# Inverse norms of a whole head pair at once, on four column tiles, in a fused FFT-attention and FFN kernel

## What was changed

- The squares of a set's four blocks are kept together (`SQS`, 2048 tokens). `norm` runs once for a set: four matmuls in a row, each with 32 of the columns of `BONES` as its weights (16 for each head) and placed on one of four column tiles of 128x32, so that the sums of block b come out on partitions 32b to 32b+31 of one bank.
- `invert` runs Ln and Exp once for a set. The result is stored to DRAM (`inv_d`, 128 KB) and loaded back in two DMAs that spread one row of each head and block over that head's 64 partitions (`INVB`, 512 KB in all). `normalize` multiplies the whole set at once, a slot later.
- Blocks 1 and 3 of `XT` are loaded in four parts rather than eight; during sets 0 and 1 there are no norms between the matmuls, one `center` comes behind the evacuation rather than ahead of it, and two folds come later.
- The output projection begins with parts 0 to 13 on all eight banks (two whole token tiles, 112 matmuls) rather than five (70 matmuls); the load of the last quarter of the output weights is issued behind the last set's way by DRAM.

```diff
+    SQS = [VH[:, 4 * 2048:5 * 2048], WK[:, 33792:35840]]
+    INVP = [VH[:, 7 * 2048:7 * 2048 + 512], WK[:, 39424:39936]]
+    INVB = [VH[:, 6 * 2048:7 * 2048], WK[:, 37376:39424]]
...
-    NPART = [8, 8, 8, 8]
+    NPART = [8, 4, 8, 4]
...
+    def norm(s):
+        pe.wait(t_bones, bank_free[7], *[sq_tok[i] for i in last_slots(s)])
+        for b in range(4):
+            def mm(e, b=b):
+                return e.matmul(PS[32 * b:32 * b + 32, 7 * 512:8 * 512], BONES[:, 48:80],
+                                SQS[own(s)][:, b * 512:(b + 1) * 512], start=True, stop=True,
+                                tile_position=(0, 32 * b))
...
+    def invert(s):
+        act.wait(norm_tok[own(s)])
+        bank_free[7] = act.mark(lambda e: e.activation(LNT, bank(7), AF.Ln))
         act.drain()
+        act.wait(inv_landed.get(s - 1) if s > 1 else None)
+        inv_tok[s] = act.mark(lambda e: e.activation(INVP[own(s)], LNT, AF.Exp, scale=-0.5))
+        sp.wait(inv_tok[s])
+        sp.wait(l_inv_out[own(s)].start(sp, inv_d.ap()[s], INVP[own(s)]))
+        sp.wait(inv_free[own(s)])
+        rows = inv_d.ap()[s].rearrange("(b a r) n -> a r b n", b=4, a=2)
+        for a in range(2):
+            inv_landed[s] = l_inv[own(s)].start(
+                sp, INVB[own(s)][64 * a:64 * a + 64, :].rearrange("p (b n) -> p b n", b=4),
+                rows[a, 0:1].broadcast_to([64, 4, 512]))
+
+    def normalize(s):
+        t = spec(s).rearrange("p (r t) -> p r t", r=2)
+        inv = INVB[own(s)][:, None, :].broadcast_to([128, 2, 2048])
+        dve.wait(inv_landed[s])
+        inv_free[own(s)] = dve.mark(lambda e: e.tensor_mul(t, t, inv))
         dve.drain()
...
-        lag = 3 if b == 0 else 1
+        lag = {0: 3, 3: 2}.get(b, 1)
...
+        evacuate(i0)
+        square(i0)
         if b == 1:
             center(("w", 2, 0))
-        evacuate(i0)
-        square(i0)
...
-        fills.append((24, lambda: (norm(i - 1), invert(i - 1))))
-        normalize(i - 2)
-        queue_pieces(i - 2)
+        if b == 0:
+            fills.append((14, lambda: (norm(s - 1), invert(s - 1))))
         project(i, whole, fills)
+        if i == 8:
+            normalize(0)
+            queue_pieces(0)
+        if b == 1:
+            normalize(s - 1)
+            queue_pieces(s - 1)
...
     out_mm(0, 0, early)
-    norm(last)
-    invert(last)
-    normalize(last)
-    queue_pieces(last)
+    norm(NSET - 1)
+    invert(NSET - 1)
+    wo_load(3)
+    normalize(NSET - 1)
+    queue_pieces(NSET - 1)
     while pieces:
         long_piece()
-    for t, nn in ((0, 1), (0, 2), (1, 0), (0, 3)):
+    for t, nn in ((0, 1), (0, 2), (1, 0), (1, 1), (1, 2), (0, 3), (1, 3)):
         out_mm(t, nn, early)
...
         if t == 1:
-            out_mm(1, 0, late)
-            out_mm(1, 1, every)
-            out_mm(1, 2, every)
-            out_mm(1, 3, every)
+            for nn in range(4):
+                out_mm(1, nn, late)
```

More of the change, by code:

```diff
@@ L123, in build_nc @@
     wos_d = nc.dram_tensor("wos", [128, 4 * 8192], BF16, kind="Internal")
+    inv_d = nc.dram_tensor("invs", [NSET, 128, 512], BF16, kind="Internal")
     out_d = nc.dram_tensor("out", [S, D], F32, kind="ExternalOutput")
@@ L144, in build_nc @@
     KC = WK[:, 28672:32768]
[L145 to L148, removed]
+    SQ2 = WK[:, 32768:33792]
+    LNT = WKF[:, 17920:18432]
+    SQS = [VH[:, 4 * 2048:5 * 2048], WK[:, 33792:35840]]
+    INVP = [VH[:, 7 * 2048:7 * 2048 + 512], WK[:, 39424:39936]]
+    INVB = [VH[:, 6 * 2048:7 * 2048], WK[:, 37376:39424]]
     T1A = VH[:, 14 * 2048:16 * 2048]
@@ L390, in evacuate, with own @@
         bank_free[bk] = bank_free[bk + 1] = evac_tok[i]
+    def own(s):
+        return 0 if s == 0 else 1
     def square(i):
@@ L394, in square @@
         src = spec(s).rearrange("p (r t) -> p r t", r=2)[:, :, b * 512:(b + 1) * 512]
-        sq = SQ2[i % 2]
-        dve.wait(evac_tok[i], norm_tok[i % 2])
-        dve.do(lambda e: e.tensor_mul(sq.rearrange("p (r t) -> p r t", r=2), src, src))
+        dve.wait(evac_tok[i], norm_tok[own(s)])
+        dve.do(lambda e: e.tensor_mul(SQ2.rearrange("p (r t) -> p r t", r=2), src, src))
         dve.drain()
-        sq_tok[i] = dve.mark(lambda e: e.tensor_add(SQS[i % 2], sq[:, 0:512], sq[:, 512:1024]))
@@ L401, in norm @@
[L401 to L405, removed]
-    inv_tok = {}
[L409 to L413, removed]
-        act.drain()
-        act.wait(inv_free[i % 2])
-        inv_tok[i] = act.mark(lambda e: e.activation(INV[i % 2], LNT[i % 2], AF.Exp, scale=-0.5))
@@ L418, in normalize @@
[L418 to L423, removed]
+        sq_tok[i] = dve.mark(lambda e: e.tensor_add(SQS[own(s)][:, b * 512:(b + 1) * 512],
+                                                    SQ2[:, 0:512], SQ2[:, 512:1024]))
+        dve.drain()
@@ new lines, in last_slots @@
+    def last_slots(s):
+        return [i for i, (q, _) in enumerate(slots) if q == s]
+    def norm(s):
[5 more added lines that the diff above has]
+                                tile_position=(0, 32 * b))
+            if b == 3:
+                norm_tok[own(s)] = pe.mark(mm)
+            else:
+                pe.do(mm)
@@ new lines, in build_nc @@
+    inv_tok = {}
+    l_inv_out = [Landing(nc, "inv_out%d" % i) for i in range(2)]
+    l_inv = [Landing(nc, "inv%d" % i) for i in range(2)]
+    inv_landed = {}
+    def invert(s):
+        act.wait(norm_tok[own(s)])
+        bank_free[7] = act.mark(lambda e: e.activation(LNT, bank(7), AF.Ln))
+        act.drain()
+        act.wait(inv_landed.get(s - 1) if s > 1 else None)
[8 more added lines that the diff above has]
+                rows[a, 0:1].broadcast_to([64, 4, 512]))
@@ L460, in build_nc, with queue_pieces @@
     pieces = []
[L462 to L470, removed]
+    def queue_pieces(s):
+        p = s // 2
+        if s % 2 == 0:
+            pieces.extend([[(scan, p, 0)], [(scan, p, 1)]])
+        else:
+            pieces.extend([[(product, p, 0), (product, p, 1)], [(product, p, 2), (product, p, 3)]])
     def long_piece():
@@ L491, in build_nc @@
     xt_load(3)
-    sp.wait(xt_landed[0][-1])
+    sp.wait(xt_landed[3][-1])
     t_sgn = l_const[2].start(sp, SGN, sgn_d.ap())
@@ L519, in build_nc @@
             part(i0, k)
-            if b == 2 and k < 2:
-                for g in (2 * k, 2 * k + 1):
+            if b == 2 and 2 <= k < 4:
+                for g in (2 * k - 4, 2 * k - 3):
                     fold_w(("w", 2, 0), g, both(g))
-                if k == 1:
+                if k == 3:
                     raw_load(("w", 3, 0))
@@ L527, in build_nc @@
                     fold_w(first[3], g, both(g))
[L528 to L531, removed]
             if k >= lag:
                 part(i1, k - lag)
[L534 to L537, removed]
             if b == 3 and 2 <= k < 4:
@@ L551, in build_nc @@
         if b == 3:
+            norm(0)
+            invert(0)
             center(("w", 3, 0))
-            norm(i0)
-            invert(i0)
     whole = [(r, c) for r in range(2) for c in range(NCH)]
@@ L597, in build_nc @@
     square(last)
-    normalize(last - 1)
     l_wo = [Landing(nc, "wo%d" % i) for i in range(4)]
@@ L604, in build_nc, with wo_load @@
         sp.wait(*pair)
-    for nn in range(4):
+    def wo_load(nn):
         sp.wait(block_last[nn])
@@ L608, in build_nc @@
                                         wos_d.ap()[:, nn * 8192:(nn + 1) * 8192]))
+    for nn in range(3):
+        wo_load(nn)
     l_x = [Landing(nc, "x%d" % i) for i in range(2)]
@@ L726, in build_nc @@
     out_mm(0, 0, early)
-    norm(last)
-    invert(last)
-    normalize(last)
-    queue_pieces(last)
+    norm(NSET - 1)
[3 more added lines that the diff above has]
+    queue_pieces(NSET - 1)
     while pieces:
         long_piece()
-    for t, nn in ((0, 1), (0, 2), (1, 0), (0, 3)):
+    for t, nn in ((0, 1), (0, 2), (1, 0), (1, 1), (1, 2), (0, 3), (1, 3)):
         out_mm(t, nn, early)
-    pool.wait(norm_tok[0], norm_tok[1], inv_tok[last])
+    pool.wait(norm_tok[1], inv_tok[NSET - 1])
     x_load(0)
```

## What the kernel has to compute

```
h = layernorm(x)
q, kv = h @ W_q.T, h @ W_kv.T            # 16 heads of 128
qf, kvf = fft(q), fft(kv)                # over the 128 of a head
qf, kvf = qf / |qf|_2, kvf / |kvf|_2     # one norm for each token and head
v = ifft(qf * cumsum(kvf, tokens)).real
x = x + layernorm(v @ W_o.T)
h = layernorm(x)
y = h @ W.T + b + top-2 gated LoRA of 8 experts, rank 16
x = x + layernorm(y)
```

## Where the time went without the edit

| what | before |
| --- | --- |
| time, median of 3 runs | 1064.87 us (1007.44 to 1100.63) |
| profiled execution: its own time, its span | 1006.4 us, 1004.7 us |
| granted TensorE clock, all cores | 0.996 to 0.998 |
| PE busy | 970.1 us (97%) |
| DVE, ACT, POOL busy | 591.5, 340.1, 62.0 us |
| median landing of a 2048 KB load of `wos` into `XT` | 9.5 us |
| median landing of a 256 KB store into `wos` | 8.6 us |
| landing of the 32 KB constants, loaded first | 1.7 and 2.9 us |

### One profiled run, no edit

How to read it: one execution, slowest core, us unless ns; L and a number is a source line. 1 busy time by engine, 2 the same in 40 slices (tenths; PEclk the granted TensorE clock), 3 DMA queues, 4 the chain that set the end, 5 groups by cost and what they waited for, 6 DMA issues and landing times.

```text
span 1004.7 us, 13984 instructions; the slowest of 8 cores (1001.6 to 1004.7 us)
## 1 busy us (share of the span) xinstructions
PE 970.1 (97%) x4989; PEld 467.9 (47%) x5089; DVE 591.5 (59%) x856; ACT 340.1 (34%) x570; POOL 62.0 (6%) x118
## 2 busy tenths in 40 slices
PE   3989999999999999999999999999999999999996
PEld 2444444444444444444444444444444444444443
DVE  3135755445554466545468777667766656656566
ACT  5145766766667745565330000000000000000001
POOL 8000000000000000000001000000000000000000
PEclk9999999999999999999999999999999999999998
DMA  9997555565566222211089988888696334243232
GB/s 130 158 167 118 85 84 105 105 109 88 86 118 105 64 43 42 43 23 21 1 286 180 172 160 160 146 147 155 132 158 194 96 94 126 64 127 98 91 105 84
DMA packets 67540, 112.23 MB, mean 112 GB/s; under 512 B 37392, under 2 KB 45840, under 8 KB 64912
## 3 DMA queue, kind: packets, MB, share of 16 engines
q0 software_dynamic: 16416, 51.42, 34.6%
q1 hardware_dynamic: 51056, 59.91, 20.6%
HBM read 120.79 MB, written 33.55 MB: 154 GB/s over the span
## 4 chain that ended last, share of the span: by engine, by line
PE 95%; DMA 2%; issue 1%; ACT 0%; POOL 0%; DVE 0%; DVEq 0%; ACTq 0%; POOLq 0%
PE PS L365 43%; PE PS L644 22%; PE PS L831 21%; PE PS L299 3%; DMA XT<-xt 2%; PE PS L783 2%; PE PS L838 1%; PE PS L323 1%; PE PS L404 1%; PE PS L879 0%; POOL WK L98 0%; POOL XT L98 0%; ACT WK L389 0%; ACT XT L911 0%; PE PS L814 0%
## 5 line engine op out<-in xcount | busy, mean ns | idle before, releaser
L365 PE MATMUL PS<-XT,WK 128*128 128x512 bf16 x1999 | 476.9, 379 | 6.0 <-ACT WK L389 2.7
L365 PEld LDWEIGHTS PS<-XT,WK 128*128 128x128 bf16 x2048 | 195.6, 98 | 220.3 <-issue 6.1
L644 PE MATMUL PS<-XT,VH 128*128 128x512 bf16 x1004 | 220.3, 379 | 1.1
L831 PE MATMUL PS<-WK,VH 128*128 128x512 bf16 x808 | 185.6, 379 | 0.6
L644 PEld LDWEIGHTS PS<-XT,VH 128*128 128x128 bf16 x1024 | 100.2, 98 | 120.8
L397 DVE TENSOR_TENSOR WK<-WK 128x1024 bf16<-128x1024 bf16 x60 | 41.5, 692 | 148.3 <-ACT WK L389 147.7
L831 PEld LDWEIGHTS PS<-WK,VH 128*128 128x128 bf16 x819 | 78.9, 98 | 91.0
L656 ACT ACTIVATE SM<-SM 128x1 f32<-128x1 f32 x48 | 14.2, 295 | 260.7 <-DVE SM L692 107.7
L281 ACT ACTIVATE WK<-PS 128x512 bf16<-128x512 f32 x116 | 68.0, 591 | 56.5 <-PE PS L299 55.1
L389 ACT ACTIVATE WK<-PS 128x1024 bf16<-128x1024 f32 x60 | 61.3, 1023 | 32.1 <-PE PS L365 28.5
L847 DVE TENSOR_TENSOR XT<-PS,XT 128x1024 f32<-128x1024 f32 x31 | 37.9, 1223 | 51.8 <-PE PS L814 47.9
(11 more groups left out here) (83 smaller groups left out, 622.9 us busy)
## 6 DMA issues: line engine op xcount, KB each, us to landing
out<-XT SPq DMA_DIRECT2D x15, 1024.0 KB, 5.4
WK<-wkv POOLq DMA_DIRECT2D x16, 512.0 KB, 6.4
WK<-wq POOLq DMA_DIRECT2D x16, 512.0 KB, 6.6
XT<-xt POOLq DMA_DIRECT2D x32, 256.0 KB, 37.5
WK<-wot POOLq DMA_DIRECT2D x16, 512.0 KB, 8.4
wos<-VH SPq DMA_DIRECT2D x32, 256.0 KB, 8.6
XT<-wos SPq DMA_DIRECT2D x4, 2048.0 KB, 9.5
WK<-x POOLq DMA_DIRECT2D x16, 512.0 KB, 8.3
```

The source lines that it names most:

```text
L365: return e.matmul(bank(bk + r), WF[s % 3][:, c * 256 + r * 128:c * 256 + (r + 1) * 128], XT[:, b * 8192 + c * 512:b * 8192 + (c + 1) * 512 ...
L644: return e.matmul(bank(bk), VH[:, c * 2048 + t * 128:c * 2048 + (t + 1) * 128], XT[:, nn * 8192 + c * 512:nn * 8192 + (c + 1) * 512], star ...
L831: pe.do(lambda e, c=c: e.matmul(bank(bk), VH[:, c * 2048 + t * 128:c * 2048 + (t + 1) * 128], wchunk(c, nn * 512, (nn + 1) * 512), start=( ...
```

## A guess before measuring

PE, busy 97% of the span, was taken to bound the kernel: 1006.4 - 5.0 (norms) - 2.5 (start) + 3.0 (banks) = 1001.9, plus about 1 us for output weights and XT: 1003 us, range 997 to 1010.

## Measured

Run time went up by 9.7%.

The changed kernel takes 1105.68 us (1099.39 to 1107.28, six runs); the kernel before took 1007.38 to 1008.09 us beside it. The ratio is 1.0965, 95% interval 1.0948 to 1.0982: slower by 97 us, where 3 us faster was forecast (1003 from 1006.4). Executions in which one die ran at a lower clock are left out of all ratios here.

What follows compares the result with a forecast made beforehand.

Steps and rivals of the forecast that it cites:

- the way through DRAM: At the output projection, the last set's chain grows by this way; under 9 us costs nothing, 5 us expected.
- the coarser parts of `XT`: Together with the later quarter of the output weights, about 1 us lost.
- The norms: In the sets, 64 norms cost 13.8 us; 16 groups of four, about 0.55 us each, 8.8 us: 5.0 us gained.
- The banks: At the output projection, token tile 2 needs token tile 0's banks, with 3.4 us of cover: 3 us of new wait.
- The start: In the first sets, the evacuation held up by a center, 2.7 us of PE wait, goes first: 2.5 us gained.
- The rival named in the prediction: Tiles run one after another, norms gain nothing; last set's DRAM way 17 us, wait 8 us: 1015 us; no separate chance.

## Afterwards

### Why the prediction was wrong

The prediction said 1003 us and the kernel took 1105.68. The main cause of the 97 us is the way of the inverse norms through DRAM, for which VectorE waits with the rest of its program behind it. Without that way for any set, all else of the change in place, the kernel took 1009.55 us: 95 of the 97 us.

**The step that failed: the way through DRAM was priced at the last set alone, and too short.** The prediction reckoned that up to 9 us of it cost nothing and expected 5, because at the output projection 112 matmuls cover it. But all 16 sets take this way, and in the others nothing was reckoned. There VectorE is ready for the multiply about 5.5 us after the Exp, so the expected 5 us would just have fit, and 9 us would not; the way took 10.1 to 42.3 us. VectorE waited 173.4 us in all for the landings. The scan, the next squares and the centering of the next weights stand behind each wait in its program; PE's wait for centered weights went from 15.5 to 91.1 us. With that wait of the first 15 sets off and the transfers kept, the kernel took about 1040 us, so 64 us of the loss is this wait. Leaving out their transfers too gave 18 us more. In PE's waits 10.5 us of this came from the late first landing and 8.0 us from the first three quarters of the output weights, which landed 22 to 23 us after their issue behind the spread of set 14, where the median in the kernel before is 9.5 us; the wait for the last quarter grew by 1.8 us. The last set's way was worth another 12.6 us, since the last quarter of the output weights was issued behind it and PE waited 10.4 us for it in that run. The prediction had 1 us for this and for the coarser parts of `XT`.

**The size of the way.** From the Exp to the multiply it took 19 us in the set shown (384.0 to 403.2) and 12.3 us at the last set, not 5. With no other load under way, in set 13, it was still 10.1 us, 8.1 of them the spread. In the set shown the store was the small part, 2.5 us; the spread of 512 KB landed 16.5 us after its issue, beside two weight loads. In set 1, behind the spread of set 0, the store alone took 21 us. With a quarter of the spread and all waits kept the kernel took 1023.76 us and VectorE's waits fell to 60.3 us. The Trainium skill, "DMA: Bandwidth & Descriptors", section "Anatomy of one DMA — SWDGE (gpsimd) path", gives about 2 us fixed plus the bytes at 436 GB/s for a DMA that GpSimd issues. These were issued by SyncE; taken over to them, as an estimate, the store would be 2.3 and the spread 3.2 us, 5.5 us in all. The store of the set shown agrees, the spread does not, and the measurement decides. The same page of the Trainium skill, section "Queues, rings and completion order", says that each DMA engine takes turns between the queues that have work for it; the landings agree: 8.1 us for the spread with no other load under way, and 16.5 us beside two weight loads.

**The stops cost twice.** While PE stood still its granted clock fell from 1.00 to 0.50, the lower of its two levels (1.2 GHz), and the next matmuls ran at that level: eight that take 1.89 us at full clock took 3.55. PE's busy time was 990.4 us, against 970.3 us for as many matmuls in the kernel without the way through DRAM and with the old start of the projection: 20 us on top of the idle time. The prediction had no term for the clock.

**Moving one thing from behind the wait was not enough.** With the centering on ScalarE, so that the folds no longer stand behind VectorE's wait, the kernel took 1081.39 us: PE then waited 48.9 us at the norms for squares from the same queue. What helped was to shorten or remove the wait at the head of the queue.

**The norms: right in kind, a little better than said.** The prediction let a group of four cost 0.55 us and gain 5.0 us in all. At full clock a group put the full-width matmuls before and behind it 0.64 us apart rather than 0.215 (84.08 to 84.72; 14 of the 16 groups agree within 0.01 us), so it cost 0.43 us, and 16 groups take 6.8 us in place of 13.8: 7.0 us gained. The Trainium skill, "TensorEngine Tiling (Array Packing)", section "Key Properties", says that different tiles can work in parallel and that changing the tiling mode drains TensorE. The trace agrees with the first, as four steps in a row would be 0.86 us, and leaves at most 0.21 us for the second, both ways together.

**The banks: right, with the clock left out.** The 3 us predicted for token tile 0's banks were 3.35 us of wait. Going back to five banks gained 5.2 us (ratio 1.0026 against 0.9974), since 36 matmuls after the wait ran 1.5 us longer than at full clock.

**The start: wrong in sign.** The prediction had 2.5 us gained, from an evacuation no longer held up. That wait is gone, but three waits of 1.1 us each for the coarser parts of `XT` and one of 1.42 us for a centering came, and the clock fell for a while: five matmuls that take 1.24 us took 2.08. Without the way through DRAM and on five banks the first output fold was at 105.69 us, after 103.65 before (by the median of the eight cores at 105.6, after 102.6), with 1.1 us of norms less ahead of it: 3 to 4 us lost. With the norms' 7.0 us this leaves 3 to 4 us of gain; that kernel was 2.6 us faster than before (ratio 0.9974). The rest, about 1 us, is not accounted for.

The rival named in the prediction, a slower end at 1015 us from a long way at the last set and norms without gain, was in the right direction by its first half: its 17 us for the way was near the measured size, but it too counted one set of sixteen.

### What to carry to other kernels

When a change puts a DMA between two operations of an engine that serves several chains, list what stands behind the wait in that engine's program order, and count it for every pass of the loop, not only at the end where the path is plain. Price a small transfer by its landing beside the traffic that runs at that moment, and ask how much slack there is at that very place. A wait of the main engine can cost its length and the slow clock after it.

### What was not expected of the hardware

Four 128x32 column tiles of 512 columns, back to back, took 0.40 us to the last result against 0.38 us for one full matmul, and cost 0.43 us between two full-width matmuls, against 0.215 for one. Spreading 512 KB from 128 KB of DRAM by two DMAs took 8.1 us with no other load under way (issued at 556.9), 8.6 us beside one weight load (issued at 495.2, multiplied at 503.8), and 16.5 us beside two. Loads of the output weights issued behind such a spread landed 22 to 23 us after their issue, where the median without it is 9.5 us.
